# An attention and expert kernel: the tensor engine's program for 71 tiles written out, with 17 down products, an earlier gelu signal and earlier gathers

**Profile.** One profiled execution on the slowest core, in us unless ns is written; L12 is line 12 of the kernel. 1 busy time (PEld: TensorE's weight loads), 2 busy tenths in 40 slices (PEclk: granted clock), 3 DMA queues, 4 the chain that ended last, 5 costly groups with the idle time before them and its releaser, 6 DMA issues.

```text
span 1358.2 us, 39788 instructions
## 1 busy us (share of the span) xinstructions
PE 1207.6 (89%) x14648; PEld 1114.4 (82%) x14649; DVE 837.5 (62%) x2226; ACT 443.8 (33%) x805; POOL 589.8 (43%) x694
## 2 busy tenths in 40 slices
PE   5989999999999999999986179999999999999920
PEld 3878988888889888898875179999999999999920
DVE  5676887887978879688885633333333333333336
ACT  2443444334444344344422122222222222222200
POOL 3444457365653656445633410324151350507544
PEclk9989999999999999999987579999999999999975
DMA  4410021030130300302003401212122121214338
GB/s 162 140 50 5 2 92 44 2 102 33 33 103 2 102 33 15 121 2 87 33 22 125 142 29 39 103 39 102 45 92 99 39 102 64 77 35 132 96 111 263
DMA packets 70209, 99.14 MB, mean 73 GB/s; under 512 B 6545, under 2 KB 62497, under 8 KB 68817
## 3 DMA queue, kind: packets, MB, share of 16 engines
q1 hardware_dynamic: 51472, 58.25, 13.4%
q0 software_dynamic: 8256, 29.76, 6.4%
q10 hardware_dynamic: 10368, 9.44, 2.0%
HBM read 60.55 MB, written 36.88 MB: 72 GB/s over the span
## 4 chain that ended last, share of the span: by engine, by line
PE 80%; POOL 6%; DVE 5%; issue 4%; ACT 2%; DMA 2%; SPq 1%; POOLq 0%; ACTq 0%; DVEq 0%
PE pM L1240 12%; PE pA L951 11%; PE pA L1227 10%; PE pS L1227 10%; PE pA L968 10%; PE pM L1082 7%; PE pY L1041 5%; PE pS L973 4%; PE pY L1251 4%; PE pM L1072 1%; POOL h L568 1%; POOL h L565 1%; PE pM L1207 1%; POOL YT L656 1%; PE pM L1101 1%
## 5 line engine op out<-in xcount | busy, mean ns | idle before, releaser
L683 ACT ACTIVATE work<-pA 128x512 f32<-128x512 f32 x224 | 132.5, 596 | 244.1 <-PE pA L951 133.3
L1733 DVE TENSOR_TENSOR YT<-pS,YT 128x704 f32<-128x704 f32 x72 | 64.2, 891 | 200.7 <-ACT YT L893 200.7
L951 PE MATMUL pA<-hT_h,big 128*128 128x512 f32 x512 | 170.6, 399 | 2.3 <-DVE big L1538 1.2
L1240 PE MATMUL pM<-big,hT_h 128*128 x864 | 160.0, 286 | 6.0 <-issue 4.0
L1227 PE MATMUL pA<-big,hC_h 128*128 x576 | 147.4, 338 | 1.1 <-DVE hC_l L1720 1.1
L1240 PEld LDWEIGHTS pM<-big,hT_h 128*128 128x128 f32 x864 | 134.6, 188 | 12.0 <-issue 9.9
L1227 PE MATMUL pS<-big,hC_h 128*128 x576 | 139.5, 324 | 0.0
L1356 DVE STREAM_TRANSPOSE AT<-sm 32x256 f32<-32x256 f32 x256 | 111.2, 434 | 43.5 <-PE pY L1041 37.4
L893 ACT ACTIVATE YT<-pA 128x704 f32<-128x704 f32 x72 | 54.7, 759 | 210.8 <-PE pS L1227 210.8
L1240 PE MATMUL pM<-big,hT_l 128*128 x432 | 121.3, 281 | 0.0
L951 PEld LDWEIGHTS pA<-hT_h,big 128*128 128x128 f32 x512 | 96.1, 188 | 27.7 <-issue 2.8
(11 more groups left out here) (229 smaller groups left out, 2974.1 us busy)
## 6 DMA issues: line engine op xcount, KB each, us to landing
expert_rows<-zrow SPq DMA_DIRECT2D x8, 1152.0 KB, 6.8
YT<-dispatched_rows SPq DMA_DIRECT2D x72, 128.0 KB, 2.1
expert_rows<-YT ACTq DMA_DIRECT2D x72, 128.0 KB, 1.7
work<-w POOLq DMA_DIRECT2D x6, 1408.0 KB, 7.3
x_sb<-x SPq DMA_DIRECT2D x8, 512.0 KB, 7.5
xr<-x SPq DMA_DIRECT2D x8, 512.0 KB, 8.1
rows<-mod_rows SPq DMA_DIRECT2D x8, 512.0 KB, 8.7
x_after_attention<-x SPq DMA_DIRECT2D x8, 512.0 KB, 3.1
```

Source lines behind the costliest of these rows:

```text
L683: nc.scalar.activation(dst, src, ACT.Copy).then_inc(s_pe, 1)
L951: last = mm(pA[:, (KD + 7 * g + i) % 2, :], still, moving, start=(k == 0 and m == 0), stop=(k == KD - 1 and m == 2))
L1240: last = mm(pXY[:, 1, 0:D], still, moving, start=(c == 0 and m == 0), stop=(c == FC - 1 and m == 2))
L1733: v.tensor_tensor(hh[:, :, :], p13[1][:, :, 0:FF // 2], gg[:, :, :], ALU.mult).then_inc(s_mu, 1)
```

**Starting point.**

| what | us |
|---|---|
| median of 3 runs (lowest to highest) | 1358.69 (1355.99 to 1370.32) |
| the profiled execution, its own time | 1359.93 |
| its span, first to last instruction | 1358.2 |
| PE busy | 1207.6 (89%), 14,648 products |
| DVE, POOL, ACT busy | 837.5, 589.8, 443.8 |
| instruction queue q8 | 93 packets, 1.52 MB |

**Reference program.**

```python
scores = softmax(xt @ router_w)
expert_weights, expert_idx = top_k(scores, 2)
h = gelu(xt @ w1[e], approximate=False) * (xt @ v1[e])
y = h @ w2[e]
out = sum_k(expert_weights[k] * y[expert_idx[k]]) + bias
x = x + gb * out
```

**Change tried.**

- PE's program for the expert stage is written out for 71 tiles (`RUN = 71`) instead of 72 tiles with a loop; ACT, DVE and SP handle 71 tiles in their loops.
- The sixth chunk of `down` has 2 products instead of 3: its unused 64 weight rows now hold the low part of the 64 real rows, and the hidden rows are written twice (`gated` has one more DVE operation over 64 columns). For this the 64 raw rows are loaded twice, and the parts are made with two more operations per expert.
- `up` raises a new semaphore `s_ma` after the gate half; `gelu` waits for that one.
- `y_high` goes into slot 0 of `big`, with a place for each of the 8 batches, and its gathers wait for the stores of the real tiles only. The counts of stores are exact for each of the two store buffers, for both rounds of gathers. DVE waits for all stores ahead of the first `finish`.

```diff
+RUN = 71
...
-            eng.dma_start(w2_raw[0:FTAIL, 5 * D:6 * D], src[5 * P:FF, :]).then_inc(arrived, 16)
+            for half in range(2):
+                eng.dma_start(w2_raw[half * FTAIL:(half + 1) * FTAIL, 5 * D:6 * D],
+                              src[5 * P:FF, :]).then_inc(arrived, 16)
...
+            def stored(last):
+
+                counts = [pool.value_load(stores_i[0:1, 2 * last + n:2 * last + n + 1], min_val=16,
+                                          max_val=8 * TILES) for n in range(2)]
+                pool.wait_ge(s_yst[0], 16)
+                for n in range(2):
+                    pool.wait_ge(s_yst[n], counts[n])
+                pool.wait_ge(s_yst[0], 16)
...
-            for n in range(2):
-                pool.wait_ge(s_yst[n], 8 * TILES)
+            stored(1)
             for b in range(BATCH):
-                if b >= AHEAD:
-                    pool.wait_ge(s_fb, TT * (b - AHEAD + 1))
-                gather(y_high[b % AHEAD], 1, b, s_yg[b % AHEAD])
+                gather(y_high[b], 1, b, s_yg[b])
...
-                act.wait_ge(s_m1, j + 1)
+                act.wait_ge(s_ma, j + 1)
...
+                    if half == 1:
+                        last.then_inc(s_ma, 1)
...
+                    if c == FC - 1:
+                        pairs = ((rows_c[0], w[0]), (rows_c[1], w[1]))
...
-            with pe.Fori(0, (TILES // 2 - 3) // 3) as turn:
-                for i in range(2, 5):
-                    tile(turn * 6 + 2 * i, 0, turn * 3 + i)
-                    tile(turn * 6 + (2 * i + 1), 1, turn * 3 + i)
-            tile(TILES - 2, 0, TILES // 2 - 1)
-            tile(TILES - 1, 1, TILES // 2 - 1, more=False)
+            for j in range(2, RUN - 1):
+                tile(j, j % 2, j // 2)
+            tile(RUN - 1, 0, RUN // 2, more=False)
...
-                v.tensor_tensor(w2_l, w2_raw, f32(w2_h), ALU.subtract).then_inc(s_wl, 1)
+                v.tensor_scalar(w2_l[:, 5 * D:6 * D], f32(w2_h)[:, 5 * D:6 * D], 0.5, None, ALU.mult).then_inc(s_wt, 1)
+                dve.wait_ge(s_wt, 1)
+                v.tensor_tensor(w2_h[FTAIL:P, 5 * D:6 * D], w2_raw[FTAIL:P, 5 * D:6 * D],
+                                f32(w2_h)[FTAIL:P, 5 * D:6 * D], ALU.subtract)
+                v.tensor_tensor(w2_l[:, 0:5 * D], w2_raw[:, 0:5 * D], f32(w2_h)[:, 0:5 * D],
+                                ALU.subtract).then_inc(s_wl, 1)
...
+                for last in range(2):
+                    tiles_ = cumf[:, EXPERTS - 2 + last:EXPERTS - 1 + last]
+                    for n, add in enumerate((0.5, -0.5)):
+                        did(v.tensor_scalar(halves_i[:, 2 * last + n:2 * last + n + 1], tiles_, add, 0.5, ALU.add, ALU.mult))
+                v.tensor_scalar(stores_i, halves_i, 16.0, None, ALU.mult).then_inc(s_plan, 1)
...
+                v.tensor_tensor(hh_flat[:, FF:FC * P], p13[1][:, 1, FF // 2 - FTAIL:FF // 2],
+                                gg[:, 1, FF // 2 - FTAIL:FF // 2], ALU.mult)
...
+            for n in range(2):
+                dve.wait_ge(s_yst[n], 8 * (RUN + 1 - 2 * n))
```

More of the change, by code:

```diff
@@ L244, in build @@
                  + [AT[:, :, :, :].rearrange("p a b n -> p (a b n)")[:, i * TT * D:(i + 1) * TT * D] for i in range(2)]]
-        y_high = [work[:, 4 * TT * D:5 * TT * D].rearrange("p (t n) -> p t n", n=D), x_sb[:, :, :]] + [
-            YT[:, i:i + 2, :].rearrange("p a (c n) -> p (a c) n", n=D) for i in (0, 2)]
-        AHEAD = len(y_high)
+        y_high = [f32(big[:, b * TT * D:(b + 1) * TT * D]).rearrange("p (t n) -> p t n", n=D) for b in range(BATCH)]
+        assert BATCH * TT * D <= SLOT
         gates = x2[:, 3, 0:TOPK * BATCH * TT].rearrange("p (k b t) -> p k b t", k=TOPK, b=BATCH)
@@ L309, in build @@
         s_xs, s_yst, s_xf, s_out = ([sem(f"s_{n}{i}") for i in range(2)] for n in ("xs", "yst", "xf", "out"))
-        s_yg = [sem(f"s_yg{i}") for i in range(AHEAD)]
+        s_yg = [sem(f"s_yg{b}") for b in range(BATCH)]
         s_plan = sem("s_plan")
@@ L456, in _ @@
             load_rows(1, 1)
-            with sp.Fori(0, TILES // 2 - 1) as pair:
+            with sp.Fori(0, RUN // 2 - 1) as pair:
                 for n in range(2):
@@ L648, in _ @@
             pool.wait_ge(s_wl, 2 * EXPERTS)
[L649 to L652 removed]
+            def stored(last):
[5 more added lines that the diff above has]
+                pool.wait_ge(s_yst[0], 16)
+            stored(0)
             def gather(dst, which, b, arrived):
@@ L903, in _ @@
             tile(1, 1, True)
-            with act.Fori(1, TILES // 2 - 1) as pair:
+            with act.Fori(1, RUN // 2) as pair:
                 tile(pair * 2, 0, True)
                 tile(pair * 2 + 1, 1, True)
-            tile(TILES - 2, 0, True)
-            tile(TILES - 1, 1, False)
-            store_rows(TILES - 1, 1)
+            tile(RUN - 1, 0, False)
+            store_rows(RUN - 1, 0)
         @block.tensor
@@ L1238, in down @@
                     rows_c = (hid_h[:, c // 3, c % 3, :], hid_l[:, c // 3, c % 3, :])
-                    for m, (still, moving) in enumerate(parts(rows_c, w)):
+                    pairs = parts(rows_c, w)
+                    if c == FC - 1:
+                        pairs = ((rows_c[0], w[0]), (rows_c[1], w[1]))
+                    for m, (still, moving) in enumerate(pairs):
                         last = mm(pXY[:, 1, 0:D], still, moving,
-                                  start=(c == 0 and m == 0), stop=(c == FC - 1 and m == 2))
+                                  start=(c == 0 and m == 0), stop=(c == FC - 1 and m == 1))
                 last.then_inc(s_m2, 1)
@@ L1268, in _ @@
             tile(1, 1, 0, first=True)
-            tile(2, 0, 1)
-            tile(3, 1, 1)
-            with pe.Fori(0, (TILES // 2 - 3) // 3) as turn:
-                for i in range(2, 5):
-                    tile(turn * 6 + 2 * i, 0, turn * 3 + i)
-                    tile(turn * 6 + (2 * i + 1), 1, turn * 3 + i)
-            tile(TILES - 2, 0, TILES // 2 - 1)
-            tile(TILES - 1, 1, TILES // 2 - 1, more=False)
-            down(TILES - 2)
-            hidden_transposed(TILES - 1)
-            down(TILES - 1)
+            for j in range(2, RUN - 1):
+                tile(j, j % 2, j // 2)
+            tile(RUN - 1, 0, RUN // 2, more=False)
+            down(RUN - 2)
+            hidden_transposed(RUN - 1)
+            down(RUN - 1)
         @block.vector
@@ L1756, in _ @@
             tiles(0)
-            with dve.Fori(1, TILES // 2 - 1) as pair:
+            with dve.Fori(1, RUN // 2 - 1) as pair:
                 tiles(pair)
[L1759 to L1762, removed]
+            take_rows(RUN - 1, 0)
+            gated(RUN - 2)
+            result(RUN - 3, 0, RUN // 2 - 1)
+            hidden_low(RUN - 2)
+            gated(RUN - 1)
+            result(RUN - 2, 1, RUN // 2 - 1)
+            hidden_low(RUN - 1)
+            result(RUN - 1, 0, RUN // 2)
             def finish(b, n):
                 dve.wait_ge(s_ul, b + 1)
-                dve.wait_ge(s_yg[b % AHEAD], 16 * TT * (b // AHEAD + 1))
+                dve.wait_ge(s_yg[b], 16 * TT)
                 if b >= 2:
```

27 lines of the change are left out of this document (18 added, 9 removed).

**Predicted.** PE's own time per tile was taken to bound the stage, gathers and reloads the end. Terms of -22.9 us up to the last copy and an end 14 us shorter gave span 1321.4, forecast 1322 us, range 1313 to 1335.

**After the run.** Faster: a run takes 2.7% less time than it did.

The changed kernel took 1326.0 us (median of 4 runs, 1322.21 to 1330.54) beside 1359.2 for the kernel before (4 runs): ratio 0.973, 95% interval 0.968 to 0.978. Forecast was 1322, range 1313 to 1335. Its profiled execution took 1325.77 us, span 1324.0.

The account below looks back on a forecast made before the run.

Parts of the forecast that it names:

- Stage as PE's own time, end as a race of gathers and reloads: Expert stage: PE's time per tile times 72; end: the later of gathers (1317.2) and reloads (1322.4, less about 1) decides.
- the lost tile: Expert stage: 71 tiles instead of 72 save one tile's period, -6.9 us.
- No loop, -5.3: Expert stage, PE: writing out the tiles saves ten back edges of 0.53 us each, -5.3 us.
- No address work, -3.7: Expert stage, PE's sequencer: written-out tiles lose address instructions, saving 0.11 us in 34 tiles, -3.7 us; bounds 0 and 3.7.
- the rival that gave it no more: Loop's back edge worth only its branch, 0.215 us, so 3.1 us of gain are missing: 1325 us; chance 0.05.
- The early gelu brings nothing of its own: Expert stage: the earlier gelu signal only covers the shorter `down`; without it 0 to 0.1 us more per tile, up to 7.
- 17 products, -8.4: `down` in the expert stage: one product of 0.118 us fewer in each of 71 tiles, -8.4 us.
- Loading the program, 0: PE's instruction queue: 23 to 30 more packets for the written-out program cost no time, 0 us.
- Opening, +1.1: Before the stage: one more load ahead of the last residual's store and two more DVE operations delay the start, +1.1 us.
- First tiles, +0.3: Stage's first tiles: PE's second transposes wait longer for DVE, which has more small operations, +0.3 us.
- The end, 14 us shorter: After the last result copy: second gathers start earlier, reloads then set the pace; 56.9 us shrinks to 43.
- the rival of DMA traffic: End: crowded DMA engines slow each reload to 7.1 or 8.5 us, kernel at 1325.7 or 1330 us; chance 0.14.

Follow-up runs that it names:

- flat_18: Changed kernel with three products in the sixth chunk of `down` again, 18 in all; span 1336.6 us, tiles 3 to 69 in 453.2 us.
- swap: Changed kernel with SP issuing the store of the last residual ahead of the loads of expert 1's weights; span 1319.1 us.
- best: Changed kernel with the edits of both `preload` and `swap`; median 1313.16 us (4 runs) beside 1320.36 for the changed kernel.
- loop_early: Changed kernel with the loop of six tiles back, early gelu and 17 products kept; span 1324.5 us, tiles 3 to 69 in 448.3 us.
- before: The kernel before the change: loop, 18 products, late gelu, 72 tiles; 1359.2 us, tiles 3 to 69 in 462.6 us.
- flat_late: Changed kernel with gelu waiting for the end of the whole `up` again; span 1325.6 us, tiles 3 to 69 in 453.2 us.
- after_again: The changed kernel run once more without an edit, as yardstick for `best` and `swap`; median 1320.36 us (5 runs).
- preload: Changed kernel with residual and gate row of batches 0 to 6 loaded during the expert stage into own buffers; span 1329.0 us.
- before_early: Kernel before with only the gelu signalled by the gate half; span 1362.0 us, tiles 3 to 69 in 455.7; same code timed later 1353.1.
- gather_late: Changed kernel with the second gathers waiting for all 71 stores, as before the change; span 1335.7 us.

**Why the prediction was right, and which steps were not.**

- **Stage as PE's own time, end as a race of gathers and reloads: right for the changed kernel.** The sum of the opening, the stage's steps and the lost tile was -22.9 for the last copy; it moved by 23.3, from 1301.27 to 1277.95. For the kernel before the reading was too narrow: "nothing that DVE, ACT or a DMA does ends last there" overlooked that PE's sequencer waited for DVE's gate product. How far that let it run ahead decided over some 9 us (462.6 before, 453.2 in `flat_18`).
- **"No loop, -5.3" and "No address work, -3.7": the total holds, the cause does not.** For tiles 3 to 69 the prediction's three terms come to 16.7 us (7.8 + 5.3 + 3.6); measured 16.9. But put on top of the early gelu, writing out gave 2.5; the rest of the 9.0 came from the early gelu. The two terms held as a total by luck: either edit alone takes most of the same loss, and both were in the change. With the early gelu a back edge costs some 0.24, close to its branch (0.215 in the earlier trace rows) and to the rival that gave it no more. That the branch is the reason isn't shown: a back edge gave the sequencer 0.6 us more work (4.9 against 4.3), and what PE sees of it depends on the lead.
- **"The early gelu brings nothing of its own": wrong.** It brought 6.9 us in the kernel before. The step looked only at the chain over ACT and DVE; the same earlier signal also lets PE's sequencer run further ahead. That the gelu is the cover for the 17th product was right: without it the tile is 0.11 longer (7.5 us over 66 tiles, forecast up to 7).
- **17 products, -8.4:** 7.5 over 66 tiles is 0.114 per tile, 8.1 over 71, forecast 0.118. Right, with the early gelu only.
- **Loading the program, 0: right.** 125 packets in a forecast of 115 to 125, and no wait of PE beside them.
- **Opening, +1.1: the link right, the size too large.** From the split to the first product the three profiles with the loads of the kernel before took 29.0 to 29.8 us, the nine with those of the changed kernel (without `swap` and `best`) 29.8 to 31.0: 0.6 more on average. `swap` shows that the landing of the store, which the step named as the link, does decide there. **First tiles, +0.3: wrong sign.** From the stage's first product to the second transposes 20.4 us passed instead of 20.7; 0.1 of that is the product that `down` lost.
- **The end, 14 us shorter: right in kind, 3 us too short in the first profile.** The first gather came at 1262.56 (forecast 1263.2) and DVE began at 1280.92 (1280.9), but the end was 46.1 long instead of 43. The terms that were too small are the reloads'. From the end of batch 0 (1285.12) to that of batch 6 (1315.41) 30.3 us passed, 10.1 a cycle where the sum had 9.9; batch 7 ended 5.1 behind it instead of 4.2, after a wait of 1.06 for its reload; and the 1 us that was taken off for a quieter end did not come. A wait of DVE for a store's landing (1.69) was not priced. The DMA share of 1.05 and 1.00 fits the rival of DMA traffic, so part of that rival may be in it. The later profile of the same kernel has 43.4, and `loop_early` 43.4 with the same code, so the forecast size is one the end does take.
- **Forecast 1322, measured 1326.0.** The span was 2.6 longer than forecast (1324.0 against 1321.4), by the end. The rest is the 1.2 that the forecast took off because the profiled execution before stood above its median; this one stood at it (1325.77).
- **The branch's own time.** A taken branch of the loop took 215 to 242 ns in these traces (`before` and `loop_early`), and ten back edges cost PE 2.5 us with the early gelu. The Trainium skill (Advanced Engine Details and Errata, Control Flow Timing) has about 108 ns for a compare-and-branch; the estimated 1.1 us by that figure is less than half of what the back edges cost.

**What to carry to other kernels.**

When an engine waits for "issue", look for the wait that its sequencer met last: as in this kernel, an earlier signal there can hide address work and branches that one would otherwise write out at the price of code. Costs that hide behind the same lead are not additive: change one at a time, in both orders, before naming what each is worth. And where the part ahead of the change differs from run to run, compare the stretch that was changed, not the span.

**What the runs showed of the hardware.**

- At a back edge of the kernel before PE's sequencer needed 4.9 us for work beside an `up` of 3.95 (three register loads of 0.30 with about as much behind each, a branch of 0.215, 16 address instructions), so its lead, 0.5 or 1.3 us, decided how much of it PE saw: 0.65 or some 0.24 us.
- A chain that is met just too late left no idle row: in `flat_late` PE reads as 100.00 busy of 100.00 us from 900 to 1000, and loses 0.11 per tile; only the period, the starts of single products and the distance of 0.06 from DVE's end show it.
- The unchanged attention half ended up to 16 us apart over these executions; the four latest (`after_again`, `preload`, `before_early`, `flat_18`) all show 0.97 from 300 to 700 us, the others read 0.99 or 1.00 there. What sets that clock was not tried.
- From the first to the last of the 32 second gathers 40.3 us passed when they began beside the stage. In `gather_late`, beside reloads and stores alone, it was 42.5, and DVE got a whole batch every 5.9 us.
- In the loop kernels a turn of six tiles, some 870 instructions on PE, brought no packet on PE's instruction queue from 860 to 1260 us (`loop_early`; 32 packets came there in the changed kernel).
